# Bias of the queries by VectorE, maximum taken off by GpSimd, and a two-deep fold of the sums

## The edit

The bias of the queries is kept as a float32 tile on all 128 partitions, made once by TensorE (from a broadcast bq) and copied out of PSUM by ScalarE. VectorE adds it to the scores as it reads them out of PSUM into an SBUF ring (now three deep), takes the maximum from that ring, and GpSimd subtracts the maximum in place. TensorE's bias matmul per half tile goes away. A PSUM bank of the scores is given back after the addition. In the fold the scaled products of three chunks may be under way, the multiplication with Wo follows two chunks behind, and ScalarE takes both halves of even chunks and the first of odd ones.

```diff
+        bias = ekr.bitcast(F32)[:, 4352:5376]
+        bqw = gt[:, 4096:6144].rearrange("p (k c m) -> p k c m", k=2, c=C)
...
         def subr(i):
-            return ekr.bitcast(F32)[:, 2816 + (i % 2) * 512:3328 + (i % 2) * 512]
+            return ekr.bitcast(F32)[:, 2816 + (i % 3) * 512:3328 + (i % 3) * 512]
...
 # TensorE: bias once, then the fold
-                o = pb[4 + c // 4][0:33, (c % 4) * 128:(c % 4) * 128 + 128]
-                t.matmul(o, bq33[:, 0, c, :], w0(c), start=True, stop=False)
-                mm = t.matmul(o, bq33[:, 1, c, :], w0(c), start=False, stop=True)
+                o = pb[4 + c // 4][:, (c % 4) * 128:(c % 4) * 128 + 128]
+                t.matmul(o, bqw[:, 0, c, :], w0(c), start=True, stop=False)
+                mm = t.matmul(o, bqw[:, 1, c, :], w0(c), start=False, stop=True)
...
-            for s in range(C + 1):
+            for s in range(C + 2):
                 if s < C:
-                    if s >= 2:
-                        t.wait_ge(nt_ev, s - 1)
+                    nb = pb[(0, 1, 6)[s % 3]]
+                    if s == 2:
+                        t.wait_ge(a_ev, 15)
+                    if s >= 3:
+                        t.wait_ge(nt_ev, s - 2)
...
-                if s >= 1:
-                    c = s - 1
+                if s >= 2:
+                    c = s - 2
                     t.wait_ge(nt_ev, c + 1)
                     if c == 1:
                         t.wait_ge(b_ev, 1)
+                    if c >= 2:
+                        t.wait_ge(g_eva, G_EVA[c - 2])
+                        if c % 2 == 1:
+                            t.wait_ge(g_evv, G_EVV[c - 2])
                     for half in range(2):
-                        if c >= 2:
-                            t.wait_ge((g_eva, g_evv)[half], c - 1)
...
 # TensorE: scores of a half tile
-                        t.wait_ge(sub_ad, n - 1)
+                        t.wait_ge(s_ad, n - 1)
...
-                    t.matmul(pb[n % 2][:, 0:512], ones33[0:33, :],
-                             brow[0:33, half * 512:half * 512 + 512], start=False,
-                             stop=True).then_inc(s_mm, 1)
+                    mm.then_inc(s_mm, 1)
...
 # ScalarE
+            a.wait_ge(b_mm, 1)
+            for half in range(2):
+                x = a.activation(bias[:, half * 512:half * 512 + 512], pb[4 + half][:, 0:512],
+                                 AF.Identity, bias=0.0, scale=1.0)
+            x.then_inc(b_ev, 1)
             for c in range(C):
-                a.wait_ge(g_mm, 2 * c + 1)
-                a.activation(gt[:, c * 1024:c * 1024 + 512], pb[2 + 2 * (c % 2)][:, 0:512],
-                             AF.Identity, bias=0.0, scale=1.0).then_inc(g_eva, 1)
+                for half in range(2 - c % 2):
+                    a.wait_ge(g_mm, 2 * c + half + 1)
+                    a.activation(gt[:, c * 1024 + half * 512:c * 1024 + half * 512 + 512],
+                                 pb[2 + 2 * (c % 2) + half][:, 0:512], AF.Identity, bias=0.0,
+                                 scale=1.0).then_inc(g_eva, 1)
...
 # VectorE: the bias row, gone; the fold
-            v.wait_ge(y_mm, 16)
-            v.memset(brow, 0.0)
-            v.memset(ones33, 1.0).then_inc(b_z, 1)
...
-            for half in range(2):
-                v.tensor_copy(brow[0:1, half * 512:half * 512 + 512], pb[4 + half][0:1, 0:512])
-                x = v.tensor_copy(btmp[:, half * 512:half * 512 + 512], pb[4 + half][32:33, 0:512])
...
-                x = v.tensor_sub(brow[32:33, half * 512:half * 512 + 512], pb[4 + half][32:33, 0:512],
-                                 btmp[:, half * 512:half * 512 + 512])
...
-                if s >= 1:
-                    c = s - 1
+                if s >= 2 and s % 2 == 1:
+                    c = s - 2
                     v.wait_ge(g_mm, 2 * c + 2)
...
 # VectorE: scores
-                    v.tensor_reduce(m, s3, AX.X, ALU.max, negate=True).then_inc(mx_rd, 1)
-                    v.wait_ge(mx_rd, n + 1)
-                    if n >= 2:
-                        v.wait_ge(eq_ex, n - 1)
-                    v.tensor_add(subr(n).rearrange("p (h f) -> p h f", h=8), s3,
-                                 m.unsqueeze(2).to_broadcast([128, 8, 64])).then_inc(sub_ad, 1)
+                    if n == 0:
+                        v.wait_ge(b_ev, 1)
+                    if n >= 3:
+                        v.wait_ge(eq_ex, n - 2)
+                    v.tensor_add(subr(n), pb[n % 2][:, 0:512],
+                                 bias[:, (n % 2) * 512:(n % 2) * 512 + 512]).then_inc(s_ad, 1)
+                    v.wait_ge(s_ad, n + 1)
+                    v.tensor_reduce(mxn(n), subr(n).rearrange("p (h f) -> p h f", h=8), AX.X,
+                                    ALU.max, negate=True).then_inc(mx_rd, 1)
...
 # GpSimd
-            for n in range(32):
-                g.wait_ge(rden, n + 1)
-                g.tensor_mul(phi(n), phi(n), rd(n)).then_inc(phn, 1)
+            for s in range(32 + S_LN):
+                if s < 32:
+                    s3 = subr(s).rearrange("p (h f) -> p h f", h=8)
+                    g.wait_ge(mx_rd, s + 1)
+                    g.tensor_add(s3, s3, mxn(s).unsqueeze(2).to_broadcast([128, 8, 64])
+                                 ).then_inc(sub_ad, 1)
+                n = s - S_LN
+                if n >= 0:
+                    g.wait_ge(rden, n + 1)
+                    g.tensor_mul(phi(n), phi(n), rd(n)).then_inc(phn, 1)
```

More of the change, by code:

```diff
@@ L151, in build_program @@
         zf = [w4.bitcast(F32)[:, i * 1024:(i + 1) * 1024] for i in range(4)]
-        zf += [ekr.bitcast(F32)[:, 4096 + i * 1024:5120 + i * 1024] for i in range(NST - 4)]
+        zf += [ekr.bitcast(F32)[:, 6144 + i * 1024:7168 + i * 1024] for i in range(NST - 4)]
         wc = ekr[:, 0:8192]
[L156 to L160, removed]
+        bias = ekr.bitcast(F32)[:, 4352:5376]
+        bqw = gt[:, 4096:6144].rearrange("p (k c m) -> p k c m", k=2, c=C)
         pb = [pst(f"pb{i}") for i in range(8)]
@@ L239, in build_program @@
         a_ev = sem("a_ev")
-        b_z = sem("b_z")
-        b_hi = sem("b_hi")
         b_ev = sem("b_ev")
@@ L244, in build_program @@
         sub_ad = sem("sub_ad")
+        s_ad = sem("s_ad")
         res_ad = sem("res_ad")
@@ L284, in subr, with mxn @@
         def subr(i):
-            return ekr.bitcast(F32)[:, 2816 + (i % 2) * 512:3328 + (i % 2) * 512]
+            return ekr.bitcast(F32)[:, 2816 + (i % 3) * 512:3328 + (i % 3) * 512]
+        def mxn(i):
+            return mx[:, (i % 3) * 8:(i % 3) * 8 + 8]
         def dblk(c):
@@ L295, in x2t @@
             return xt[:, b:b + 128]
+        G_EVA = [2, 3, 5, 6, 8, 9, 11, 12]
+        G_EVV = [0, 1, 1, 2, 2, 3, 3, 4]
         def ek4(i):
@@ L389, in _ @@
                         mm.then_inc(a_mm, 1)
-            t.wait_ge(b_col, 4)
+            t.wait_ge(b_col, 2)
             for c in range(C):
-                o = pb[4 + c // 4][0:33, (c % 4) * 128:(c % 4) * 128 + 128]
-                t.matmul(o, bq33[:, 0, c, :], w0(c), start=True, stop=False)
-                mm = t.matmul(o, bq33[:, 1, c, :], w0(c), start=False, stop=True)
+                o = pb[4 + c // 4][:, (c % 4) * 128:(c % 4) * 128 + 128]
+                t.matmul(o, bqw[:, 0, c, :], w0(c), start=True, stop=False)
+                mm = t.matmul(o, bqw[:, 1, c, :], w0(c), start=False, stop=True)
             mm.then_inc(b_mm, 1)
@@ L402, in _ @@
             t.wait_ge(y_ev, 16)
-            for s in range(C + 1):
+            for s in range(C + 2):
                 if s < C:
-                    if s >= 2:
-                        t.wait_ge(nt_ev, s - 1)
+                    nb = pb[(0, 1, 6)[s % 3]]
[3 more added lines that the diff above has]
+                        t.wait_ge(nt_ev, s - 2)
                     for kc in range(C):
                         b = kc * 1024 + s * 128
-                        t.matmul(pb[s % 2][:, 0:128], w3[:, b:b + 128], yt[:, b:b + 128],
+                        t.matmul(nb[:, 0:128], w3[:, b:b + 128], yt[:, b:b + 128],
                                  start=(kc == 0), stop=False)
-                    t.matmul(pb[s % 2][:, 0:128], kring[0:1, s * 128:s * 128 + 128],
+                    t.matmul(nb[:, 0:128], kring[0:1, s * 128:s * 128 + 128],
                              kring[0:1, 2048 + s * 128:2176 + s * 128],
                              start=False, stop=True).then_inc(n_mm, 1)
-                if s >= 1:
-                    c = s - 1
+                if s >= 2:
+                    c = s - 2
                     t.wait_ge(nt_ev, c + 1)
@@ L451, in _ @@
                     if n >= 2:
-                        t.wait_ge(sub_ad, n - 1)
+                        t.wait_ge(s_ad, n - 1)
                     for kc in range(C):
                         wb = kc * 1024 + half * 512
-                        t.matmul(pb[n % 2][:, 0:512], x2t(lt, kc), w1[:, wb:wb + 512],
-                                 start=(kc == 0), stop=False)
```

(53 more changed lines are left out.)

## The program it belongs to

```python
q = split_heads(x @ Wq.T + bq)                       # 16 heads of 64
...
phi = softmax(einsum('bhld,hdf->bhlf', q, W0))       # over the 64 features of a head
num = einsum('bhlf,bhfd->bhld', phi, N)              # N: sums over the tokens, alpha x v
den = einsum('bhlf,bhf->bhl', phi, D)
ctx = num / (den + EPS)
x = layernorm(x + ctx @ Wo.T + bo)
```

## The kernel as it stood

| | before |
|---|---|
| time, median of 3 runs | 425.05 us (424.64 to 425.53) |
| profiled execution: time | 424.88 us |
| its span, slowest core | 423.3 us (cores 417.4 to 423.3) |
| TensorE busy | 379.9 us (90%) |
| VectorE busy | 245.8 us (58%) |
| ScalarE busy | 204.3 us (48%) |
| GpSimd busy | 61.0 us (14%) |

### Its profile

One profiled execution on the slowest core, in us unless ns is written; L12 is line 12 of the kernel. 1 busy time (PEld: TensorE's weight loads), 2 busy tenths in 40 slices (PEclk: granted clock), 3 DMA queues, 4 the chain that ended last, 5 costly groups with the idle time before them and its releaser, 6 DMA issues.

```text
span 423.3 us, 7032 instructions; the slowest of 8 cores (417.4 to 423.3 us)
## 1 busy us (share of the span) xinstructions
PE 379.9 (90%) x2251; PEld 187.4 (44%) x2251; DVE 245.8 (58%) x482; ACT 204.3 (48%) x367; POOL 61.0 (14%) x71
## 2 busy tenths in 40 slices
PE   0499999979999995899999999999999997969990
PEld 0045555545445552444444454444454443424440
DVE  1136787870012337875666676777768881077764
ACT  1035555551111110357677778887775500146675
POOL 8500000000000000113222222322222006000000
PEclk9999999998999997999999999999999998979996
DMA  6999999999200009100000000000000006814444
GB/s 82 160 170 171 162 158 176 168 173 172 56 2 0 2 0 173 27 2 0 2 2 2 2 0 3 0 2 2 1 2 0 2 1 99 152 50 197 178 196 175
DMA packets 9381, 30.88 MB, mean 73 GB/s; under 512 B 1409, under 2 KB 2049, under 8 KB 8450
## 3 DMA queue, kind: packets, MB, share of 16 engines
q0 software_dynamic: 6320, 21.83, 31.8%
q1 hardware_dynamic: 3026, 8.61, 5.2%
HBM read 43.88 MB, written 8.39 MB: 123 GB/s over the span
## 4 chain that ended last, share of the span: by engine, by line
PE 77%; DVE 8%; DMA 7%; issue 3%; POOL 2%; ACT 2%; POOLq 0%; DVEq 0%; ACTq 0%
PE pb L351 14%; PE pb L323 13%; PE pb L455 13%; PE pb L480 13%; PE pb L435 7%; DMA w<-wk 4%; DMA w<-convb,expidx 3%; PE pb L470 2%; PE pb L457 2%; PE pb L337 2%; PE pb L501 2%; PE pb L339 2%; PE pb L513 2%; DVE yt L819 1%; DVE lnst L952 1%
## 5 line engine op out<-in xcount | busy, mean ns | idle before, releaser
L323 PE MATMUL pb<-xt,w 128*128 128x512 bf16 x256 | 65.2, 398 | 16.9 <-DMA xt<-xT 14.2
L435 PE MATMUL pb<-w,xt 128*128 128x512 bf16 x256 | 60.8, 386 | 1.5 <-ACT yt L681 1.5
L455 PE MATMUL pb<-w,xt 128*128 128x512 bf16 x256 | 60.5, 379 | 0.0
L480 PE MATMUL pb<-gt,ekr 128*128 128x512 bf16 x256 | 60.5, 379 | 0.0
L351 PE MATMUL pb<-ekr,xr 128*128 128x512 bf16 x256 | 58.7, 387 | 0.9 <-ACT ekr L597 0.9
L1002 POOL TENSOR_TENSOR ekr<-ekr,kring 128x512 bf16<-128x512 bf16 x32 | 36.9, 1153 | 107.6 <-ACT kring L620 107.6
L592 ACT ACTIVATE kring<-pb,smallsb 128x512 bf16<-128x512 f32 x32 | 22.0, 687 | 52.7 <-PE pb L323 52.7
L323 PEld LDWEIGHTS pb<-xt,w 128*128 128x128 bf16 x256 | 24.0, 100 | 43.9 <-issue 23.2
L435 PEld LDWEIGHTS pb<-w,xt 128*128 128x128 bf16 x256 | 25.0, 99 | 33.1 <-issue 5.0
L351 PEld LDWEIGHTS pb<-ekr,xr 128*128 128x128 bf16 x256 | 25.0, 100 | 30.1 <-issue 3.3
L602 ACT ACTIVATE yt<-pb 128x512 bf16<-128x512 f32 x16 | 9.6, 597 | 54.2 <-PE pb L351 54.2
(11 more groups left out here) (149 smaller groups left out, 511.4 us busy)
## 6 DMA issues: line engine op xcount, KB each, us to landing
out<-yt SPq DMA_DIRECT2D x16, 512.0 KB, 2.7
xr<-xtok POOLq DMA_DIRECT2D x4, 1024.0 KB, 55.2
xt<-xT POOLq DMA_DIRECT2D x3, 1024.0 KB, 34.2
w<-wk POOLq DMA_DIRECT2D x8, 256.0 KB, 18.4
w<-wq POOLq DMA_DIRECT2D x1, 2048.0 KB, 76.6
w<-wv POOLq DMA_DIRECT2D x1, 2048.0 KB, 88.7
w<-wo POOLq DMA_DIRECT2D x1, 2048.0 KB, 99.0
w<-wbase POOLq DMA_DIRECT2D x1, 2048.0 KB, 14.0
```

Source lines behind the costliest of these rows:

```text
L323: mm = t.matmul(pb[i % 2][:, 0:512], w1[:, c * 1024 + kc * 128:c * 1024 + kc * 128 + 128], xt[:, ltb * 4096 + kc * 512:ltb * 4096 + kc * 5 ...
L435: mm = t.matmul(bank[:, 0:512], x2t(lt, kc), w2[:, wb:wb + 512], start=(kc == 0), stop=(alone and kc == C - 1))
L455: t.matmul(pb[n % 2][:, 0:512], x2t(lt, kc), w1[:, wb:wb + 512], start=(kc == 0), stop=False)
L480: mm = t.matmul(pb[5 + half][:, 0:512], phi(2 * lt + c // 4)[:, (c % 4) * 128:(c % 4) * 128 + 128], gt[:, c * 1024 + half * 512:c * 1024 + ...
```

## A guess before measuring

TensorE was taken to bound both places where the change acts, or to stand idle for VectorE there. 425.05 - 8.3 (fold) - 10.2 (bias matmuls) = 406.5, plus 1 us for stalls: 407.5 us, range 403 to 414.

## On the chip

Faster: a run takes 4.7% less time than it did.

The changed kernel takes 405.83 us (median of 4, 405.40 to 406.37) against 425.09 us of the kernel before: 19.3 us less. The ratio on record is 0.9527, 95% interval 0.9506 to 0.9548; the quotient of the two medians is 0.9547, at the upper end of it. The forecast was 407.5 us, range 403 to 414.

The account below looks back on a forecast made before the run.

Parts of the forecast that it names:

- The fold, forecast 8.3 us earlier: Fold: without VectorE's bias row, eight chunks at 1.14 us plus start-up take 10.5 us; scores begin about 8.3 us earlier.
- the number of evictions: Fold: two chunks ask three evictions of ScalarE and one of VectorE, which should fit into TensorE's 1.14 us a chunk.
- The bias matmul, forecast 32 x 0.32 = 10.2 us: Score stage: each half tile loses a 33-row matmul that breaks the pipelining and holds TensorE 0.32 us; 32 make 10.2 us.
- One microsecond for stalls, in the two places: Fold and score stage, where the change acts: 1 us allowed for stalls, taking the sum from 406.5 to 407.5 us.
- GpSimd's pass, estimated at 1.2 to 2 us: Score stage: subtracting the maximum adds a GpSimd pass of 1.2 to 2 us, which fits a step of about 4.5 us.
- The way to a slower end: Score stage: GpSimd's pass takes 4 us, its step 5.2 us, GpSimd bounds the stage: 439 us; chance of slower 0.04.
- The delay of the exponentials should stay hidden: Score stage: scores to exponential lengthens by about GpSimd's pass, hidden since transposes come two steps later; TensorE bounds at 4.2 us.

## Looking back

### Why the prediction was right

The main cause of the 19.3 us is TensorE's time. 11.6 us come from the query stage, where 32 bias matmuls of 33 rows went away, and 8.25 us from the fold, where TensorE no longer waits for VectorE to make the bias row.

- *The fold, forecast 8.3 us earlier, measured 8.25.* The forecast took 1.14 us a chunk from the old fold for all eight chunks and dropped the wait; the changed fold ran at 1.14 us and took 10.7 us, forecast 10.5. But 1.14 us was not the old fold's smooth pace: it held between two chunks, and the later ones took 1.34 us. With the fold alone put back to one chunk ahead it took 11.7 us and the kernel 407.54 us, so the bias row is 7.25 of the 8.25 us, and the deeper order, with ScalarE's larger share, brought the other 1.0. That the new order reaches 1.14 us was argued from the number of evictions, and held; that the row read for it was no steady one was luck. The forecast also didn't say that part of the old fold's loss was clock: after the 4.97 us of waiting the granted clock was 0.50 over 5 us, worth some 2.2 us, and this went away with the wait. It was in the sum only since the sum was made from start and end of the fold.
- *The bias matmul, forecast 32 x 0.32 = 10.2 us, measured 11.6.* This is the term that was mis-sized. 0.32 us was read from the start of the bias matmul to the next transposes. But the matmul also starts late: its weights are loaded only as the matmul before it ends, where those of 128 rows are loaded 0.21 us ahead of their matmul. The steps got shorter by 0.42 us each, from 9.10 to 8.25 us for two, which would be 13.6 us for 32; about 1.7 us of it were lost to new waits at the stage's start. A ninth matmul of 33 rows, put back on zeros, brought 12.2 us back; one of 128 rows only 6.3 us. So the reason given, that 33 rows break the pipelining of the matmuls, is shown, and about half of what the bias cost was its shape, not its columns.
- *One microsecond for stalls, in the two places.* The query stage alone had more: TensorE was idle for 1.70 us in its first 20 us, where it had been idle for 0.01. With a 33-row matmul put back the stage took 155.0 us against 154.4 before, so beside that matmul the new arrangement costs 0.6 us; the rest of the idle time shows only once the matmul is gone. The bias term too small and the stalls too small partly cancel.
- *GpSimd's pass, estimated at 1.2 to 2 us, measured 1.04.* The way to a slower end, a pass of 4 us that makes the stage GpSimd's, didn't come about. The Trainium skill, "GPSIMD Engine Reference", section 4.1, calls GpSimd about twice as slow as VectorE for two-input elementwise work. Here the same subtraction took 0.70 us on VectorE and 1.04 us on GpSimd, 1.5 times.
- *The delay of the exponentials should stay hidden.* In the middle of the stage it did: TensorE was busy for all of 95 us. In the first 20 us it didn't: of the 1.70 us of idle time 1.2 were waits of the transposes for exponentials. The move to GpSimd was worth having all the same, which the forecast didn't price: with the subtraction on VectorE the kernel took 410.84 us, some 4 to 5 us more. VectorE then needed 8.77 us for two steps, more than TensorE's 8.25; it fell behind by 4 us, and TensorE lost time where the stage fills and where it drains.

### What to carry to other kernels

In a stage where TensorE is full, ask of each matmul not only how many columns it streams but whether its row count is that of its neighbours: one odd shape in a run cost a weight load that wasn't hidden, on both sides, 0.38 us instead of 0.20. Where TensorE waits for a small chain of another engine, look for a slower clock behind the wait and count it (some 2.2 us after 4.97 us here). Take a pace from several periods of a trace, not from one. And read the period of every engine, not only of the one that is full: VectorE at 8.77 us against TensorE's 8.25 showed nothing in TensorE's busy time for some 50 us, and was paid at the end.

### What the runs showed of the hardware

A tiny instruction of VectorE waited for a pass of GpSimd to end. In the changed kernel the scaling of a single column (both inputs in SBUF) took 682 ns in the median and up to 848; with the subtraction on VectorE it had 148 ns in the median, and 151 in the kernel before. This is the answer to that line in the changed kernel:

```profile
L827 DVE SCALAR_TENSOR_TENSOR lnst<-lnst x16: 149/682/848, 194.4 to 313.1; 128x1 f32<-128x1 f32 x16
```

The changed kernel's timeline shows one, GpSimd's row and then VectorE's:

```profile
227.20 1.04 POOL L1005 TENSOR_TENSOR ekr<-ekr,mx 128x512 f32<-128x512 f32 x1 [1.75 <-DVE mx L856]
```

```profile
227.41 0.85 DVE L827 SCALAR_TENSOR_TENSOR lnst<-lnst 128x1 f32<-128x1 f32 x1 [0.35 <-ACT lnst L665]
```

It begins at 227.41 and ends at 228.26, just behind GpSimd's end at 228.24. So it is with all of them on this core: the 12 of 16 that begin during a pass of GpSimd end 0.01 to 0.02 us after it, two of them after the bf16 product, and the 4 that begin beside none take 0.15 or 0.16 us. The kernel before had two such waits, at the end of its stage. The additions with one input in PSUM kept their time (0.69 us for the bias, 0.68 us for the residual), beside GpSimd or not. The Trainium skill, "SBUF — State Buffer", section "Who interferes with whom", says that an instruction of VectorE with two SBUF inputs is held up by one of GpSimd that reads SBUF, and one with at most one such input isn't; the trace agrees on both counts. It costs a part of what the move gives: VectorE is rid of 32 passes of 0.70 us, 22.5 us, and gets 16 waits of (556 - 189) ns in the mean, 5.9 us.
